# NNMF loop: the corrected reciprocal kept in PSUM, and the channel sum as two float32r matmuls

### What is the reference?

```python
# NNMF part of the reference (8 images, 48 channels, 56 x 56, 4 groups, 3 x 3 taps, 25 iterations)
h0 = jnp.full((N, O, H, W), 1.0 / O, dtype=x.dtype)

def body(i, h):
    recon = conv_transpose2d(h, w, padding, groups)
    ratio = x / (recon + EPS)
    h = h * conv2d(ratio, w, padding, groups)
    if normalize_channels:
        h = h / (h.sum(axis=1, keepdims=True) + EPS)
    return h
return lax.fori_loop(0, n_iterations, body, h0)
...
x = _L0_conv_ref(x, ...)                  # layer norm, the NNMF above, an MLP
t = _to_tokens(x)
t = t + _L1_attn_ref(_ln_t(t), ...)       # attention without softmax
t = t + _L1_ffn_ref(_ln_t(t), ...)        # a quantized feed-forward layer
x = _from_tokens(t, x)
```

### Which lines change?

The reciprocal of the reconstruction is now corrected in PSUM by two dependent steps, and then multiplied by `xn`; the tile `guess` is no longer used in the loop. The channel sum was one float32 matmul of `group_sum`. Now ScalarE rounds `group_sum` to `sum_hi`, GpSimd makes the rest `sum_lo`, and two float32r matmuls add both into the same bank. GpSimd waits for the first `newton_ready` of the update and for `group_ready`, where it waited for the second `guess_ready`. `sum_hi` and `sum_lo` are allocated for the whole of the NNMF.

```diff
--- before.py
+++ after.py
@@ -55,6 +55,8 @@
         ratio_lo = sb("ratio_lo", [HALOED, 2, GB, PADDED], F32R)
         pair_sum = sb("pair_sum", [CORE, 2, BW])
         group_sum = sb("group_sum", [CORE, 2, BW])
+        sum_hi = sb("sum_hi", [CORE, BW], F32R)
+        sum_lo = sb("sum_lo", [CORE, BW], F32R)
         sinv = sb("sinv", [CORE, BW])
         snorm = sb("snorm", [CORE, BW])
         rec0 = sb("rec0", [CORE, BW])
@@ -70,8 +72,6 @@
         with nc.sbuf_tensor("ln1_square", [CORE, GB, SIDE], F32) as square, \
              nc.sbuf_tensor("ln1_scalars", [CORE, GB, SIDE], F32) as scalars, \
              nc.sbuf_tensor("newton", [HALOED, GROUPS, BW], F32) as newton, \
-             nc.sbuf_tensor("sum_hi", [CORE, BW], F32R) as sum_hi, \
-             nc.sbuf_tensor("sum_lo", [CORE, BW], F32R) as sum_lo, \
              nc.sbuf_tensor("snewton", [CORE, BW], F32) as snewton, \
              nc.sbuf_tensor("w_raw", [CG, GROUPS, CG * TAPS * TAPS], F32) as w_raw:
             prepare(nc, sem, locals(), x_dram, ln1_w, ln1_b, w_nnmf, x_scratch, w_scratch)
@@ -596,14 +596,15 @@
 def iterate(nc, sem, T, h_dram):
 
     h, xn, psum, bias = T["h"], T["xn"], T["psum"], T["bias"]
-    rinv, guess, ratio = T["rinv"][0:CORE], T["guess"][0:CORE], T["ratio"]
+    rinv, ratio = T["rinv"][0:CORE], T["ratio"]
     h_hi, h_lo, ratio_hi, ratio_lo = T["h_hi"], T["h_lo"], T["ratio_hi"], T["ratio_lo"]
-    ones_row, pair_sum, group_sum = T["ones_row"], T["pair_sum"], T["group_sum"]
+    ones_r, pair_sum, group_sum = T["ones_r"], T["pair_sum"], T["group_sum"]
+    sum_hi, sum_lo = T["sum_hi"], T["sum_lo"]
     sinv, snorm = T["sinv"], T["snorm"]
     sums = psum[0:CORE, SUM_BANK, 0:BW]
 
-    names = ("h_hi_ready h_lo_ready recon_ready log_ready rinv_ready newton_ready guess_ready ratio_ready ratio_hi_ready "
-             "ratio_lo_ready update_ready u_ready pair_ready group_ready csum_ready slog_ready sinv_ready snewton_ready "
+    names = ("h_hi_ready h_lo_ready recon_ready log_ready rinv_ready product_ready newton_ready ratio_ready ratio_hi_ready "
+             "ratio_lo_ready update_ready u_ready pair_ready group_ready sum_hi_ready sum_lo_ready csum_ready slog_ready sinv_ready snewton_ready "
              "snorm_ready h_ready").split()
     S = {n: sem(n) for n in names}
     ratio_halo = [sem(f"ratio_halo{i}") for i in range(2)]
@@ -631,12 +632,14 @@
                             last.then_inc(S["recon_ready"], 1)
                 if (task := st.task(LAG_SUM)) is not None:
                     n, _, q = task
-                    pe.wait_ge(S["group_ready"], q + 1)
+                    pe.wait_ge(S["sum_hi_ready"], q + 1)
+                    pe.wait_ge(S["sum_lo_ready"], q + 1)
                     if st.task(LAG_CONV + 1) is not None:
                         pe.wait_ge(S["u_ready"], 2 * st.task(LAG_CONV + 1)[2] + 2)
                     if st.task(LAG_CONV) is None and st.task(LAG_SUM + 1) is not None:
                         pe.wait_ge(S["snorm_ready"], st.task(LAG_SUM + 1)[2] + 1)
-                    pe.matmul(sums, ones_row[:], group_sum[:, n % 2], start=True, stop=True).then_inc(S["csum_ready"], 1)
+                    pe.matmul(sums, ones_r[:], sum_hi[:], start=True, stop=False)
+                    pe.matmul(sums, ones_r[:], sum_lo[:], start=False, stop=True).then_inc(S["csum_ready"], 1)
                 if (task := st.task(LAG_CONV)) is not None:
                     n, _, q = task
                     pe.wait_ge(S["ratio_hi_ready"], q + 1)
@@ -684,6 +687,12 @@
                     act.activation(sinv[:], sums, ACT.Ln, bias=bias[:, 1:2]).then_inc(S["slog_ready"], 1)
                     act.wait_ge(S["slog_ready"], q + 1)
                     act.activation(sinv[:], sinv[:], ACT.Exp, scale=-1.0).then_inc(S["sinv_ready"], 1)
+                if (task := st.task(LAG_PAIR)) is not None:
+                    n, _, q = task
+                    act.wait_ge(S["group_ready"], q + 1)
+                    if st.task(LAG_SUM) is not None:
+                        act.wait_ge(S["csum_ready"], st.task(LAG_SUM)[2] + 1)
+                    act.activation(sum_hi[:], group_sum[:, n % 2], ACT.Copy).then_inc(S["sum_hi_ready"], 1)
                 if (task := st.task(LAG_HI)) is not None:
                     n, turn, q = task
                     act.wait_ge(ratio_halo[n % 2], 32 * (IMAGES // 2 * turn + n // 2) + 32)
@@ -701,10 +710,11 @@
                 dve.wait_ge(S["rinv_ready"], 2 * q + k + 1)
                 if st.task(1) is not None:
                     dve.wait_ge(S["ratio_ready"], 2 * st.task(1)[2] + k + 1)
-                dve.tensor_tensor(half(guess, k), half(xn[:, st.task(0)[0]], k), half(rinv, k), ALU.mult)\
-                    .then_inc(S["guess_ready"], 1)
                 dve.scalar_tensor_tensor(bank_half(RECON, k), bank_half(RECON, k), EPS_NMF, half(rinv, k),
-                                         ALU.add, ALU.mult).then_inc(S["newton_ready"], 1)
+                                         ALU.add, ALU.mult).then_inc(S["product_ready"], 1)
+                dve.wait_ge(S["product_ready"], 2 * q + k + 1)
+                dve.scalar_tensor_tensor(bank_half(RECON, k), bank_half(RECON, k), 2.0, half(rinv, k),
+                                         ALU.subtract, ALU.mult, reverse0=True).then_inc(S["newton_ready"], 1)
 
             def step(st):
                 if st.task(0) is not None:
@@ -718,7 +728,7 @@
                         .then_inc(S["pair_ready"], 1)
                     dve.wait_ge(S["pair_ready"], q + 1)
                     if st.task(LAG_PAIR + 2) is not None:
-                        dve.wait_ge(S["csum_ready"], st.task(LAG_PAIR + 2)[2] + 1)
+                        dve.wait_ge(S["sum_lo_ready"], st.task(LAG_PAIR + 2)[2] + 1)
                     dve.tensor_tensor(group_sum[:, n % 2], pair_sum[:, 0], pair_sum[:, 1], ALU.add).then_inc(S["group_ready"], 1)
                 if st.task(0) is not None:
                     residual(st, 1)
@@ -736,11 +746,10 @@
                     n, _, q = task
                     for k in range(2):
                         dve.wait_ge(S["newton_ready"], 2 * q + k + 1)
-                        dve.wait_ge(S["guess_ready"], 2 * q + k + 1)
                         if st.task(2) is not None and k == 0:
                             dve.wait_ge(S["ratio_lo_ready"], st.task(2)[2] + 1)
-                        dve.scalar_tensor_tensor(half(ratio[0:CORE, n % 2], k), bank_half(RECON, k), 2.0, half(guess, k),
-                                                 ALU.subtract, ALU.mult, reverse0=True).then_inc(S["ratio_ready"], 1)
+                        dve.tensor_tensor(half(ratio[0:CORE, n % 2], k), bank_half(RECON, k), half(xn[:, n], k), ALU.mult)\
+                            .then_inc(S["ratio_ready"], 1)
                 if (task := st.task(LAG_CONV)) is not None:
                     n, _, q = task
                     for k in range(2):
@@ -764,12 +773,19 @@
 
             def step(st):
                 if (task := st.task(0)) is not None:
-                    pool.wait_ge(S["guess_ready"], 2 * task[2] + 2)
+                    pool.wait_ge(S["newton_ready"], 2 * task[2] + 1)
+                if (task := st.task(LAG_PAIR)) is not None:
+                    pool.wait_ge(S["group_ready"], task[2] + 1)
                 if (task := st.task(-1)) is not None:
                     n, _, q = task
                     pool.wait_ge(S["h_hi_ready"], q + 1)
                     pool.tensor_tensor(h_lo[:, n % 2, :, 1:1 + SIDE], rows_of(h[:, n]), h_hi[:, n % 2, :, 1:1 + SIDE].bitcast(F32),
                                        ALU.subtract).then_inc(S["h_lo_ready"], 1)
+                if (task := st.task(LAG_PAIR)) is not None:
+                    n, _, q = task
+                    pool.wait_ge(S["sum_hi_ready"], q + 1)
+                    pool.tensor_tensor(sum_lo[:], group_sum[:, n % 2], sum_hi[:].bitcast(F32), ALU.subtract)\
+                        .then_inc(S["sum_lo_ready"], 1)
                 if (task := st.task(LAG_HI)) is not None:
                     n, _, q = task
                     pool.wait_ge(S["ratio_hi_ready"], q + 1)
```

### What does the profiler show before the change?

One profiled execution on the slowest core, in us unless ns is written; L12 is line 12 of the kernel. 1 busy time (PEld: TensorE's weight loads), 2 busy tenths in 40 slices (PEclk: granted clock), 3 DMA queues, 4 the chain that ended last, 5 costly groups with the idle time before them and its releaser, 6 DMA issues. The chain is left out here.

```text
span 3522.9 us, 46080 instructions
## 1 busy us (share of the span) xinstructions
PE 3260.6 (93%) x16286; PEld 2640.8 (75%) x16286; DVE 2883.1 (82%) x3230; ACT 1884.3 (53%) x2238; POOL 1556.2 (44%) x618
## 2 busy tenths in 40 slices
PE   4758999999999999999999999999999995888886
PEld 2446888888888888888888888888888884544552
DVE  3865989989989999899899999899899995576663
ACT  3424555555555555555555555555555552797783
POOL 4643544444444445445445444444444452333330
PEclk8878999999999999999999999999999997999995
DMA  5000111111111111111111111111111114110200
GB/s 114 11 13 10 20 20 18 19 19 18 19 19 18 19 19 18 19 19 18 19 18 19 19 18 19 19 18 19 19 18 19 19 24 83 28 28 14 41 14 14
DMA packets 88108, 80.73 MB, mean 23 GB/s; under 512 B 43062, under 2 KB 86910, under 8 KB 86910
## 3 DMA queue, kind: packets, MB, share of 16 engines
q1 hardware_dynamic: 87102, 80.15, 14.8%
q10 hardware_dynamic: 960, 0.00, 0.0%
HBM read 19.85 MB, written 14.49 MB: 10 GB/s over the span
## 5 line engine op out<-in xcount | busy, mean ns | idle before, releaser
L771 POOL TENSOR_TENSOR h_lo<-h,h_hi 120x1568 fp32r<-120x1568 f32 x192 | 634.3, 3304 | 1404.1 <-DVE guess L704 1402.9
L662 ACT ACTIVATE rinv<-banks,bias 96x784 f32<-96x784 f32 x384 | 349.9, 911 | 1239.2 <-PE banks L109 1227.0
L109 PE MATMUL banks<-ratio_hi,taps_hi 120*96 120x392 f32 x2412 | 899.9, 373 | 16.3 <-DVE ratio_lo L560 8.4
L109 PE MATMUL banks<-ratio_lo,taps_hi 120*96 120x392 f32 x2412 | 841.4, 349 | 0.0
L109 PE MATMUL banks<-ratio_hi,taps_lo 120*96 120x392 f32 x2412 | 839.0, 348 | 0.0
L109 PE MATMUL banks<-h_hi,taps_hi 120*96 120x392 f32 x2304 | 798.8, 347 | 25.7 <-POOL h_lo L771 25.7
L109 PE MATMUL banks<-h_hi,taps_lo 120*96 120x392 f32 x2304 | 797.9, 346 | 0.0
L109 PE MATMUL banks<-h_lo,taps_hi 120*96 120x392 f32 x2304 | 795.5, 345 | 0.0
L776 POOL TENSOR_TENSOR ratio_lo<-ratio,ratio_hi 120x1568 fp32r<-120x1568 f32 x192 | 633.8, 3301 | 13.1 <-ACT ratio_hi L692 13.1
L704 DVE TENSOR_TENSOR guess<-xn,rinv 96x784 f32<-96x784 f32 x384 | 373.0, 971 | 275.5 <-ACT rinv L665 275.5
L753 DVE TENSOR_TENSOR h<-h,snorm 96x1568 f32<-96x1568 f32 x192 | 562.5, 2929 | 0.1
(11 more groups left out here) (198 smaller groups left out, 3350.7 us busy)
## 6 DMA issues: line engine op xcount, KB each, us to landing
ratio<-ratio SPq DMA_DIRECT2D x400, 63.0 KB
h<-h SPq DMA_DIRECT2D x384, 63.0 KB
xn<-x_scratch SPq DMA_DIRECT2D x32, 147.0 KB
h_scratch<-h SPq DMA_DIRECT2D x64, 73.5 KB
x_in<-in_x SPq DMA_DIRECT2D x8, 588.0 KB, 9.7
h_in<-h_scratch SPq DMA_DIRECT2D x8, 588.0 KB, 13.5
out<-result SPq DMA_DIRECT2D x8, 588.0 KB, 6.3
x_scratch<-in_x SPq DMA_DIRECT2D x8, 294.0 KB, 6.2
```

The costliest lines, as they stand in the source:

```text
L109: last = pe.matmul(out, T[taps][:, kind, t, :], v[:, g * BLOCKS:(g + 1) * BLOCKS, at:at + SIDE], start=(n == 0), stop=(n == 3 * TAPS - 1))
L662: act.activation(half(rinv, k), bank_half(RECON, k), ACT.Ln, bias=bias[:, 1:2])\
L771: pool.tensor_tensor(h_lo[:, n % 2, :, 1:1 + SIDE], rows_of(h[:, n]), h_hi[:, n % 2, :, 1:1 + SIDE].bitcast(F32), ALU.subtract).then_inc(S ...
```

### What were the times without the change?

| | value |
|---|---|
| PE (TensorE matmul) busy | 3260.6 us, 93% |
| DVE (VectorE) busy | 2883.1 us, 82% |
| ACT (ScalarE) busy | 1884.3 us, 53% |
| POOL (GpSimd) busy | 1556.2 us, 44% |
| 330 to 1500 us: PE, DVE, ACT, POOL busy | 1170.00, 1057.17, 623.58, 551.72 us |
| granted TensorE clock, 330 to 1500 us | 1.00 |

### Did it help?

Faster: a run takes 1.5% less time than it did.

The changed kernel took 3482.56 us, the median of four runs (3475.51 to 3490.29), against 3536.56 us of the kernel before (four runs). The ratio is 0.9854, with a 95% interval from 0.9835 to 0.9873. The profiled execution took 3490.29 us, with a span of 3488.6 us.

A forecast was written before the change was run, and what follows sets the result against it. TensorE was taken as the limit, busy throughout at 13.88 us an update. The cheaper channel sum saves 0.28 us an update, 55 us over 192 updates, giving likeliest 3482 us, within 3464 to 3515 us.

The forecast's parts named there:

- The price of the sum: TensorE's channel sum: two float32r matmuls take 0.37 us instead of 0.65 us, saving 0.28 us an update.
- The sum over the loop: Whole loop: 0.28 us saved in each of 192 updates makes 55 us.
- the remaining slack of about 0.1 us: Ahead of the convolution's fourth group on TensorE: about 0.1 us estimated left before it would wait for snorm.
- The phase of snorm: Before the convolution's fourth group: 0.6 us slack, of which the earlier convolution takes 0.28 and two dependent pairs 0.2.
- new work an update: ScalarE gains 0.57 us against 6.3 us idle; GpSimd gains about 0.8 us and waits 7.3 us an update.
- its risk: GpSimd's work meets VectorE's h and snorm product, snorm holds the convolution: 14.0 us an update, about 3560 us; slower 0.04.

### Why was the prediction right, with one term too large?

**The cause.** The change makes the kernel 1.46% faster (3536.56 to 3482.56 us, ratio 0.9854) because the channel sum costs TensorE less, in a loop in which TensorE is never idle. With the new channel sum alone (two float32r matmuls, the old reciprocal) the kernel took 3475.22 us against 3535.38 us, and with the new reciprocal alone 3531.16 us, a ratio of 0.9994 whose interval holds 1. So the whole gain belongs to the sum.

**The price of the sum.** The prediction read 0.65 us for the float32 matmul, assumed 0.37 us for the two float32r ones, and forecast 0.28 us less an update. The timeline after has the stretch from the last reconstruction matmul to the second matmul of the convolution at 0.73 us, where it was 1.02 us: 0.29 us less. This step held. The Trainium skill, page "FP8 and Floating Point Precision", section "TensorE Precision Notes", says that a true FP32 product takes four passes through the array; the trace agrees in kind, as the float32 sum took 0.65 us and an ordinary float32r matmul of the same width 0.18 us, 3.6 times less.

**The sum over the loop.** The prediction took 0.28 us times 192 updates, 55 us. The mean update went from 13.86 to 13.63 us, and 0.23 us times 192 is 44 us, which is what the loop became shorter in the two traces (43.8 us). The step that failed is the belief that the remaining slack of about 0.1 us would do in every update. It does in seven of eight. At each turn of the program's loop (eight updates) snorm, VectorE's corrected reciprocal of the channel sum, comes about 0.3 us late, in the kernel before as well (14.14 us from one snorm to the next, then 13.58 us). There snorm ends 0.68 us before the matmul that needs it, the first of the convolution's fourth group, 0.41 us at the turn, and nothing is lost. In the changed kernel it ends only 0.15 to 0.20 us before it, and the load of that matmul's weights, which runs ahead of the matmul, already waits for snorm in every update. At the turn the lateness is then paid in full: TensorE loses 0.27 us, 0.03 to 0.04 us an update. An ordinary update gained 0.27 us (13.59 us, the mean of 13.55 and 13.63, against 13.86).

**Why the median still fits.** The median moved by 54 us, about the forecast's 55, and that agreement is partly luck. Execution times of the kernel before lie about 3526 or about 3537 us, those of the kernel after about 3476 or about 3489 us. In the traces the loop starts at 337 to 338 us in the executions of a lower group and at 346 to 350 us in those of an upper one, so the groups differ ahead of the loop; why is not shown. Compared within the lower or the upper group the gain is 48 to 50 us; the medians fell on different mixtures. The same holds of the kernel with the new sum alone: all four of its runs lie in the lower group, and there its gain is 51 us, about that of the full change. The loop's 44 us comes from one trace of each kernel, and the few microseconds between it and these 48 to 50 us stay open.

**The phase of snorm.** The prediction said that the earlier convolution and the two dependent VectorE steps would use up nearly all of the slack ahead of the convolution's fourth group: 0.6 us less 0.28 less 0.2. That was right. Between the end of snorm and the first matmul of that group lie 0.68 us in the kernel before, mostly 0.35 to 0.39 us with the new sum alone (0.3 less), 0.46 to 0.49 us with the new reciprocal alone (0.2 less), and 0.15 to 0.20 us with both. With one matmul of the sum left out as well, TensorE had 0.18 us less to do, which over 192 updates is 35 us, but the kernel took 3477.39 us, only 5 us less than the changed kernel, and TensorE waited for snorm in every update (57.0 us in 188 waits). So after the change TensorE's work and the chain reconstruction, reciprocal, correction, snorm, fourth group are of the same length.

**GpSimd and VectorE.** The prediction gave ScalarE 0.57 us and GpSimd 0.8 us of new work an update; they measured 0.52 and 1.04 us, and both engines still wait more than 5 us an update. It named as its risk that GpSimd's shifted work would meet VectorE's product of h and snorm more than before. That did not happen, because GpSimd starts h_lo after group_sum, about 0.8 us earlier: the product takes 2.99 us, as before the change (2.96). With GpSimd started where it used to start, the product took 3.84 us on average, the loop 7.6 us more, and the kernel 3501.13 us. (Of the 19 us between the medians part is again the mixture: within a group it is 13 to 14 us. What lies between that and the 7.6 us of the loop, which is from one trace of each, stays open.) This carries over to the new reciprocal only. With the old one, whose two steps do not depend on each other, the late start and a product of 3.92 us did no harm (3475.22 us): the old steps take VectorE 0.24 us less an update, so the long product just fits and snorm still ends 0.35 to 0.39 us ahead of the fourth group. So what the new reciprocal costs, the early start about makes good. Whether the kernel with the new sum and the old reciprocal is faster than the full change can't be said: its loop was 5.7 us shorter in the traces, about what TensorE's loss at the turns of the loop comes to in the full change, but the intervals of the two ratios (0.9816 to 0.9850, 0.9835 to 0.9873) overlap.

### What carries over to other kernels?

When one engine is busy without a gap, price a change by what it takes from that engine, and read the price from the two instructions around the piece, not from the duration of its records. Then work out the slack of every value that this engine waits for: here, with a tenth of a microsecond left, a small lateness that was hidden before (0.3 us once in eight updates) was paid in full, and a further saving of 35 us on the engine brought 5. Compare the length of the changed stretch, first instance to last, before comparing whole executions whose other stages differ by more than the effect.

### What did the runs show that was not expected?

**VectorE's product with two SBUF inputs is held back by GpSimd.** The product of h and snorm (1568 columns) takes 1.78 us where no GpSimd instruction runs beside it, as in this row of the timeline of the changed kernel, where ratio_lo started at 2896.82 and lasted 3.29 us:

```profile
2900.48 1.78 DVE L762 TENSOR_TENSOR h<-h,snorm 96x1568 f32<-96x1568 f32 x1
```

It takes 2.00 us on average with the new reciprocal alone, 2.99 us in the changed kernel, 3.84 us with GpSimd started late and 3.92 us with the new sum alone; the overlap with GpSimd's instruction is 0.35, 1.34, 2.19 and 2.27 us on average, so the product takes 1.65 us plus the overlap in each. In one update with GpSimd started late it began 2.25 us before GpSimd's instruction ended and took 3.90 us, 2.1 us more than alone. The VectorE products with one input in PSUM (96x784) beside the same GpSimd instruction kept their 0.96 us. The Trainium skill, page "SBUF — State Buffer", section "SBUF: two separate sides", says that of a VectorE instruction with two SBUF inputs and a GpSimd instruction that reads SBUF the one that starts first holds a shared port pair as an exclusive lock for its whole length, and that the other fully blocks. The trace agrees: the added time is nearly the overlap.

**A dependent pair on VectorE costs a tenth of a microsecond.** The two correction steps of one half of an update start 1.01 us apart when the second waits for the first, as in the changed kernel (1504.33 and 1505.34), and 0.89 us apart when they are independent, as guess and the product behind it are before the change:

```profile
1486.71 0.97 DVE L704 TENSOR_TENSOR guess<-xn,rinv 96x784 f32<-96x784 f32 x1
1487.60 0.97 DVE L706 SCALAR_TENSOR_TENSOR banks<-banks,rinv 96x784 f32<-96x784 f32 x1
```

Two such pairs an update are about 0.24 us of VectorE's time, and with them alone snorm came 0.2 us closer to the matmul that waits for it.
